# Adding two biases by matmuls of two rows in PSUM instead of by sums on GpSimd

### Which function is being tuned?

```python
h = relu(layernorm(x))
q, k, v = split(h @ Wq.T + bq), split(h @ Wk.T + bk), split(h @ Wv.T + bv)
attn = softmax(where(adj == 0, -inf, q @ k.T / sqrt(32)))
x = x + merge(attn @ v) @ Wo.T + bo
h = relu(layernorm(x))
deg = adj.sum(1)
x = x + deg * (h @ Wi.T + b) + adj @ (h @ Wj.T)
```

### What does the change do?

Both biases are scaled by 64 and split into a high and a low f16 row (`bias16`, partitions 0 and 1). A last matmul into each half of the bank of an output product, and into the message half of a message tile's bank, multiplies two rows of ones by these two rows. Since the message bank's second half is now m plus bias, the neighbours' sums carry the bias times the degree. The sums on GpSimd, the spread on ScalarE and their semaphores go.

```diff
+        bias16 = sb("bias16", [P, 2, D], F16)
+        ones16 = sb("ones16", [P, P], F16)
...
-        def add_own_bias(eng, r, order, tile):
-            i = r.plan.messages(tile)
-            eng.wait_ge(*r.count("ownbias", i))
-            eng.wait_ge(*r.count("relu", order + 1))
-            eng.tensor_tensor(base[:, tile, :], base[:, tile, :], own_bias[:, :], ALU.add).then_inc(r.sems["self"], 1)
...
         def own_terms(eng, r, tile):
             i = r.plan.messages(tile)
             eng.wait_ge(*r.count("m32", i))
-            eng.wait_ge(*r.count("self", i))
...
+            def add_bias(to, i):
+
+                return pe.matmul(to, ones16[0:2, :], bias16[0:2, i, :], start=False, stop=True)
...
             def output_product(r, m):
...
+                if r is ROUNDS[0]:
+                    pe.wait_ge(s_half, 1)
+                    pe.wait_ge(s_biaso, 1)
                 for t in range(2):
                     at = (2 * m + t) * P
                     for i, (o_part, w_part) in enumerate(TERMS):
                         for c in range(KC):
-                            mm = pe.matmul(bank[:, D * t:D * t + D], o16[:, o_part, c, at:at + P],
+                            pe.matmul(bank[:, D * t:D * t + D], o16[:, o_part, c, at:at + P],
                                            w16[:, w_part, c, WO:WO + D], start=(i + c == 0),
-                                           stop=(i == 2 and c == KC - 1))
+                                           stop=False)
+                    mm = add_bias(bank[:, D * t:D * t + D], 0)
                 mm.then_inc(r.sems["side"], 1)
...
             def messages(r, tile):
...
-                        mm = pe.matmul(bank[:, :], turned[:, h_part, tile % 2, c, :], w16[:, w_part, c, WI:WI + 2 * D],
-                                       start=(i + c == 0), stop=(i == 2 and c == KC - 1))
+                        pe.matmul(bank[:, :], turned[:, h_part, tile % 2, c, :], w16[:, w_part, c, WI:WI + 2 * D],
+                                  start=(i + c == 0), stop=False)
+                mm = add_bias(bank[:, D:2 * D], 1)
                 mm.then_inc(r.sems["side"], 1)
...
-            def spread_own_bias(r, tile):
-
-                i = r.plan.messages(tile)
-                if i > 1:
-                    act.wait_ge(*r.count("self", i - 1))
-                elif r.known("self", 0):
-                    act.wait_ge(*r.count("self", 0))
-                nc.scalar.activation(own_bias[:, :], bias_msg[:, :], ACT.Copy, scale=deg[:, tile:tile + 1]
-                                     ).then_inc(r.sems["ownbias"], 1)
...
-                nc.vector.scalar_tensor_tensor(out=bias_o[:, :], in0=o_ps[:, 0:D], scalar=1.0 / W_SCALE,
-                                               in1=bias_o[:, :], op0=ALU.mult, op1=ALU.add).then_inc(s_biaso, 1)
+                nc.vector.scalar_tensor_tensor(out=bias_o, in0=o_ps[:, 0:D], scalar=1.0 / W_SCALE,
+                                               in1=bias_o, op0=ALU.mult, op1=ALU.add).then_inc(s_bias32, 1)
+                dve.wait_ge(s_bias32, 1)
+                nc.vector.tensor_scalar(bias_hi, bias32, W_SCALE, None, ALU.mult).then_inc(s_bias16, 1)
+                dve.wait_ge(s_bias16, 1)
+                nc.vector.scalar_tensor_tensor(out=bias16[:, :, :], in0=bias32, scalar=W_SCALE, in1=bias_hi,
+                                               op0=ALU.mult, op1=ALU.subtract).then_inc(s_biaslo, 1)
+                dve.wait_ge(s_biaslo, 1)
+                nc.vector.tensor_copy(bias16[0:1, :, :], bias_hi[0:1, :, :]).then_inc(s_biaso, 1)
...
             def first_residual(r, m):
...
-                dve.wait_ge(*r.count("xbias", order + 1))
+                dve.wait_ge(*r.count(("x0", "x1")[(norm + r.plan.flip) % 2], 16 * (norm // 2 + 1)))
...
-            def x_bias(r, m):
-                norm = r.plan.norms.index(("tail", m))
-                pool.wait_ge(*r.count(("x0", "x1")[(norm + r.plan.flip) % 2], 16 * (norm // 2 + 1)))
-                if r is ROUNDS[0] and m == 0:
-                    pool.wait_ge(s_biaso, 1)
-                for t in range(2):
-                    op = nc.gpsimd.tensor_tensor(x_in[:, (norm + r.plan.flip) % 2, t, :], x_in[:, (norm + r.plan.flip) % 2, t, :], bias_o[:, :],
-                                                 ALU.add)
-                op.then_inc(r.sems["xbias"], 1)
```

More of the change, by code:

```diff
@@ L197, in totals @@
         out["ht"] = 16 * norms
-        out |= {n: tails for n in ("xbias", "x1done")}
-        out |= {n: 2 * tails for n in ("m32", "msghi", "msglo", "ownbias", "self", "base")}
+        out |= {n: tails for n in ("x1done",)}
+        out |= {n: 2 * tails for n in ("m32", "msghi", "msglo", "base")}
         if self.prev:
@@ L257, in gnn_kernel @@
         bias_qk = sb("bias_qk", [P, 2, KC], F32)
-        bias_o = sb("bias_o", [P, D], F32)
-        bias_msg = sb("bias_msg", [P, D], F32)
-        own_bias = sb("own_bias", [P, D], F32)
+        bias16 = sb("bias16", [P, 2, D], F16)
+        ones16 = sb("ones16", [P, P], F16)
         minus_half = sb("minus_half", [P, 2], F32)
@@ L299, in gnn_kernel @@
         adj16 = flat[:, NT * N:NT * N + N].bitcast(F16).rearrange("p (t n) -> p t n", t=2)
+        bias32 = base[:, 0:2, :]
+        bias_o = bias32[:, 0, :]
+        bias_hi = base[:, 2, :].bitcast(F16).rearrange("p (a c) -> p a c", a=2)
         bias_v = inv_unit[:, 0:KC]
@@ L328, in gnn_kernel @@
         s_biasps = sem("s_biasps")
+        s_bias32 = sem("s_bias32")
+        s_bias16 = sem("s_bias16")
+        s_biaslo = sem("s_biaslo")
         s_biaso = sem("s_biaso")
@@ L376, in gnn_kernel @@
             "vkept",
-            "xbias",
             "x1done",
@@ L381, in gnn_kernel @@
             "msglo",
-            "ownbias",
-            "self",
             "base",
@@ L399, in x1_of, with h_hi @@
             return base[:, 2 * m:2 * m + 2, :]
+        def h_hi(eng, r, order):
+            eng.wait_ge(*r.count("relu", order + 1))
+            if r.known("ht", order):
+                eng.wait_ge(*r.count("ht", 16 * order))
+            eng.tensor_copy(h16[:, 0, :, :], h32[:, :, :]).then_inc(r.sems["hhi"], 1)
         def h_lo(eng, r, order):
@@ L421, in copied, with message_hi @@
             return m32[:, plan.copies.index((kind, index)) % 2, :]
+        def message_hi(eng, r, tile):
+            eng.wait_ge(*r.count("m32", r.plan.messages(tile)))
+            eng.tensor_copy(msg16[:, tile, 0, :], copied(r.plan, "m", tile)[:, D:2 * D]).then_inc(r.sems["msghi"], 1)
         def message_lo(eng, r, tile):
@@ L619, in _ @@
                                  allow_slow_non_contiguous=True).then_inc(s_const, 16)
-                    for to, of in ((bias_o, b_o), (bias_msg, b_msg)):
-                        sp.dma_start(to[:, :], of.to_broadcast([P, D])).then_inc(s_const, 16)
+                    for i, of in enumerate((b_o, b_msg)):
+                        sp.dma_start(bias32[:, i, :], of.to_broadcast([P, D])).then_inc(s_const, 16)
             a_round(SETUP, -1)
@@ L963, in side @@
                     copy_sums(r, i)
-                for t in range(2):
-                    for order, job in r.plan.norms_at(s, t):
-                        if job[0] == "tail":
-                            spread_own_bias(r, 2 * job[1] + t)
                 for t in range(2):
@@ L1081, in negative_mean @@
                                                in1=rstd[:, at], op0=ALU.mult, op1=ALU.mult).then_inc(r.sems["negmean"], 1)
[L1083 to L1087, removed]
             def qk_hi(r, n, which):
@@ L1110, in first_residual @@
                 dve.wait_ge(*r.count("x1done", order + 1))
[L1112 to L1115, removed]
             def side(r, s):
@@ L1126, in side @@
                 for order, _ in r.plan.norms_at(s, r.plan.split):
-                    h_hi(r, order)
+                    h_hi(dve, r, order)
                     if not r.plan.own:
@@ L1138, in side @@
                 for tile in r.plan.piece_at(s, "m", 1):
-                    message_hi(r, tile)
+                    message_hi(dve, r, tile)
                     if not r.plan.own:
@@ L1223, in side @@
                         o_lo(pool, r, k)
-                for m in r.plan.piece_at(s, "o", -1):
-                    x_bias(r, m)
                 for order, _ in r.plan.norms_at(s, -6):
@@ L1235, in side @@
                         v_lo(r, n)
[L1236 to L1239, removed]
                 if r.plan.own:
@@ L1255, in a_round @@
                         repeat_inverse(r, k)
+            nc.gpsimd.memset(ones16[:, :], 1.0)
             nc.gpsimd.memset(minus_half[:, :], -0.5).then_inc(s_half, 1)
```

### What did one profiled run look like?

One profiled execution on the slowest core, in us unless ns is written; L12 is line 12 of the kernel. 1 busy time (PEld: TensorE's weight loads), 2 busy tenths in 40 slices (PEclk: granted clock), 3 DMA queues, 4 the chain that ended last, 5 costly groups with the idle time before them and its releaser, 6 DMA issues.

```text
span 1385.6 us, 33847 instructions
## 1 busy us (share of the span) xinstructions
PE 1263.4 (91%) x11846; PEld 861.0 (62%) x11846; DVE 1179.6 (85%) x2836; ACT 1123.6 (81%) x2170; POOL 833.2 (60%) x1200
## 2 busy tenths in 40 slices
PE   3589989899989999999999999899999999899987
PEld 2346655577656775577755776567755777556654
DVE  5489989888889888988898888888899888888873
ACT  4389988888888887888888888888888888788863
POOL 1035656766667656766667666676567666574462
PEclk9889999999999999999999999999999999999998
DMA  6656765656555765567656666556656675652331
GB/s 228 175 123 142 156 134 121 137 134 153 139 129 122 153 148 127 125 136 157 145 127 134 129 152 133 135 119 155 155 126 127 137 158 145 123 123 71 71 78 47
DMA packets 467848, 184.52 MB, mean 133 GB/s; under 512 B 361568, under 2 KB 458208, under 8 KB 467680
## 3 DMA queue, kind: packets, MB, share of 16 engines
q1 hardware_dynamic: 467680, 182.36, 58.1%
HBM read 64.82 MB, written 33.55 MB: 71 GB/s over the span
## 4 chain that ended last, share of the span: by engine, by line
PE 58%; DVE 13%; issue 9%; DMA 7%; ACT 5%; POOL 4%; SPq 3%; DVEq 0%; ACTq 0%; POOLq 0%
PE t_ps L661 15%; PE s_ps L650 11%; PE o_ps L683 9%; PE side_ps L796 7%; DMA h_t<-h 5%; PE side_ps L736 5%; PE side_ps L775 4%; DVE probs L1032 3%; PE side_ps L747 3%; PE o_ps L689 2%; DVE probs L1048 2%; ACT probs L853 2%; DVE probs_t L1039 2%; SPq L553 2%; POOL probs L1210 1%
## 5 line engine op out<-in xcount | busy, mean ns | idle before, releaser
L1032 DVE CUSTOM_DVE_ANT_0 probs<-s_ps,mask_add 128x1024 f32<-128x1024 f32 x504 | 614.6, 1220 | 135.3 <-PE s_ps L650 130.0
L853 ACT ACTIVATE probs<-probs,neg_max 128x1024 f32<-128x1024 f32 x504 | 580.9, 1153 | 142.3 <-DVE neg_max L1032 139.9
L1210 POOL TENSOR_TENSOR probs<-probs 128x256 f16<-128x256 f32 x504 | 348.0, 690 | 393.8 <-DVE probs L1048 393.8
L661 PE MATMUL t_ps<-ident,probs 128*128 128x128 f32 x3024 | 428.6, 276 | 42.1 <-ACT probs_t L859 23.3
L661 PEld LDWEIGHTS t_ps<-ident,probs 128*128 128x128 f32 x3024 | 354.0, 141 | 177.6 <-issue 53.3
L859 ACT COPY probs_t<-t_ps 128x512 f32<-128x512 f32 x512 | 295.0, 576 | 34.0 <-PE t_ps L661 28.3
L650 PE MATMUL s_ps<-k_op,q_op 128*128 128x512 f16 x1024 | 308.8, 384 | 9.7 <-DMA k_op<-qk_next 9.2
L683 PE MATMUL o_ps<-probs_t,v_op 128*32 128x256 f32 x3072 | 208.0, 389 | 7.0 <-DVE o L1061 6.9
L1039 DVE COPY probs_t<-t_ps 128x256 f32<-128x256 f32 x512 | 210.9, 412 | 2.0 <-PE t_ps L661 2.0
L1048 DVE CAST probs<-probs 128x256 f16<-128x256 f32 x504 | 178.5, 354 | 0.2 <-ACT probs L853 0.2
L650 PEld LDWEIGHTS s_ps<-k_op,q_op 128*128 128x128 f16 x1024 | 86.5, 98 | 100.6 <-issue 38.8
(11 more groups left out here) (89 smaller groups left out, 1346.4 us busy)
## 6 DMA issues: line engine op xcount, KB each, us to landing
x_in<-in_x SPq DMA_DIRECT2D x64, 256.0 KB, 3.2
qk_next<-qk SPq DMA_DIRECT2D x32, 256.0 KB, 2.6
probs_t<-probs SPq DMA_TRANSPOSE x512, 2.5
qk_other<-qk SPq DMA_DIRECT2D x32, 256.0 KB, 2.6
out<-base SPq DMA_DIRECT2D x32, 256.0 KB, 2.5
v_next<-m SPq DMA_DIRECT2D x24, 256.0 KB, 2.4
v_op<-v_next SPq DMA_DIRECT2D x16, 384.0 KB, 3.7
probs_t<-in_adj SPq DMA_DIRECT2D x8, 512.0 KB, 12.0
```

The lines of the kernel that those rows point to most:

```text
L661: mm = pe.transpose(t_ps[:, half, P * j:P * j + P], probs_of(u)[:, P * k:P * k + P], ident32[:, :])
L853: nc.scalar.activation(at, at, ACT.Exp, bias=neg_max[:, u:u + 1], scale=-1.0, accum_out=row_sum[:, u:u + 1]).then_inc(r.sems["exp"], 1)
L1032: nc.vector.tensor_tensor_reduce(out=probs_of(u), in0=s_ps[:, u % 2, :], in1=mask_add[:, 2 * qb + qt, :], scale=-1.0, scalar=3e38, op0=ALU ...
L1210: nc.gpsimd.tensor_tensor(probs16[:, u % 4, 1, :], probs_of(u)[:, KT * P:N], probs16[:, u % 4, 0, :], ALU.subtract).then_inc(r.sems["plo"], 1)
```

### How fast was the old version?

| what | value |
|---|---|
| time, median of 3 runs (lowest to highest) | 1388.84 us (1388.7 to 1391.35) |
| the profiled execution's own time | 1387.42 us |
| its span | 1385.6 us |
| busy PE, DVE, ACT, POOL | 91%, 85%, 81%, 60% |
| x plus `bias_o`, POOL, L1204 | 64 times, 45.5 us |
| `base` plus `own_bias`, POOL, L433 | 64 times, 47.1 us |
| spread of `own_bias`, ACT, L942 | 64 times, 32.5 us |
| granted TensorE clock, mean | 0.985 of full speed |

### What did the forecast say?

The prediction took TensorE to bound the kernel where the change acts. It summed 1388.8 + 14 (columns) + 5 (tiling) - 8 (removed work) = 1400 us, with 1388 to 1414 as the range.

### Faster or slower?

Slower: a run takes 0.73% more time than it did.

The changed kernel takes 1400.64 us (median of 6 runs, 1394.6 to 1407.15) against 1389.24 us of the kernel before in its 6 runs. The ratio is 1.0073, with a 95% interval of 1.0043 to 1.0104: slower by 0.7%.

A forecast was written before the change was run, and what follows sets the result against it.

The forecast's parts named there:

- TensorE bounds the kernel: Between 180 and 1310 us TensorE is almost back to back; what is put into its stream mostly lengthens the run.
- 14 us of columns: In TensorE's stream, 128 added bias matmuls of 256 f16 columns, 0.109 us each, cost 14 us.
- there may be a cost at the change: Two-row bias matmuls between matmuls of 128 may change the array's tiling: up to 14 us more, counted as 5.
- Together 8 us come back.: Removed GpSimd and ScalarE work on the path: 4.2 us of VectorE's deviation waits plus 4 us of ScalarE copy delays.
- 4 us from ScalarE: The spread bias, 0.5 us in 64 steps, delays ScalarE copies for which TensorE waits 17.9 us; 4 us counted.
- The other side: Bias matmuls fill TensorE's gaps, no tiling charge, some 25 us recovered against 14 added: about 1378 us; chance of faster 0.18.

### Why the sum came out and two of its terms did not

The main cause of the 0.7% is the price of 128 matmuls of two rows in TensorE's nearly full stream: without these matmuls the changed kernel took 1369.48 us, so they cost 31.2 us, against 19.6 us that the removals on GpSimd and ScalarE gave back (1389.03 to 1369.48). Two thirds of the price is not arithmetic. With the same matmuls over all 128 rows, zeros in all but two, the kernel took 1379.95 us, 20.7 us less than the changed kernel and 0.7% faster than the kernel before.

- **That TensorE bounds the kernel and additions to its stream mostly lengthen it.** Right for the additions: about three quarters of them reached the end. The 128 matmuls over all rows cost 10.5 us (1379.95 - 1369.48), where 14 us of columns were counted; the two-row ones 31.2 us, where their stretches in the chain of waits add up to 41. But TensorE is not the only bound: a sum taken off GpSimd alone shortened the kernel by 18.7 us.
- **That "there may be a cost at the change" of tiling, counted with 5 us.** This is the first term that was mis-sized. The chain shows 0.1 us going to two rows and 0.11 coming back, which is 27 us for all 128 bias matmuls; 20.7 of them reached the end. The warning row had been read: two score matmuls behind matmuls of 128 rows and 32 columns took 0.54 instead of 0.43 us. But it was taken as a possibility for one side of the stretch, at most 14 us, and then cut to a third. A change of tiling is paid on both sides: one matmul of 512 columns and two rows took 0.32 us where its columns need 0.22, and those behind it 0.11 us more. The page TensorEngine Tiling (Array Packing) of the Trainium skill, section Key Properties, states that changing the tiling mode drains TensorE; these traces agree, with 0.21 us for there and back. They show besides that the weight load of a two-row matmul starts with it and not, as with 128 rows, 0.10 us ahead of it beside the matmul in front.
- **"Together 8 us come back."** This is the second mis-sized term: 19.6 us came back. The place was right: leaving out the sum of x and bias alone gave 18.7 us and removed VectorE's wait for the deviation. The size was read from the row of the wait itself, 4.2 us. Moving one of these sums a step earlier, with nothing left out, gave 9 us. In each of seven rounds VectorE had waited 0.61 us, and its next instruction, the product for the negative mean, then took 0.62 us beside GpSimd where it takes 0.15 with the sum moved: 7.5 us in all where the row of the wait shows 4.2. TensorE's wait for the copies that VectorE makes later fell with it from 14.0 to 7.0 us. The other half of the 18.7 us stays open. A cast on VectorE beside the sum took 0.54 us instead of 0.28; the page SBUF — State Buffer of the Trainium skill, section Who interferes with whom, states that VectorE's casts in its two-port modes and GpSimd take turns on one pair of ports. The trace agrees for that cast, which ended 0.15 us behind the sum, though its row names no mode, and what it is worth in the end was not measured.
- **4 us from ScalarE.** Alone, leaving out the spread bias and its sum gave 7.9 us; with the sum of x gone too it added about 1 us (1370.29 to 1369.48), which the runs cannot tell from nothing. With both gone TensorE waited 22.3 us for the transposed h, against 15.9 with only the sum of x gone: part of what is saved may turn into this other wait.
- **The other side, about 1378 us, if no tiling were charged.** This is nearly what the kernel with bias matmuls over all 128 rows took, 1379.95 us: 10.5 us of cost and 19.6 back, where 14 and 25 had been counted.

That the forecast of 1400 us met 1400.64 so closely is luck, because the two errors had opposite signs: 12 us too little for the matmuls (19 instead of 31) and 12 us too little for what comes back (8 instead of 20).

### What carries over to other kernels?

A matmul of two rows among full ones was paid here by its columns and by two changes of tiling; where TensorE has little idle time, fill the rest of the rows with zeros, which took the same columns without the changes. A row of waits is not what removing the wait is worth: here the instruction behind the wait was longer too, and 9 us came back for 4.2 us of waiting. Before moving work to TensorE, look whether its place on the other engine is the trouble: with one sum moved by a step (1380.80 us), the kernel before was 0.7% faster with no change of engines, as much as the bias matmuls over 128 rows gave (1379.95 us).

### What did the runs show of the hardware?

A change of tiling between 128 rows and two cost about 0.1 us in each direction at a granted clock of 1.00, and no more with more columns in the matmul between (0.21 us extra with 256 columns and with 512). The weight load of a two-row matmul did not run ahead beside the matmul in front (the load queue sat idle for 42.4 us ahead of the 128 of them, and for 1.4 us with 128 rows). A cast of 128x256 from f32 to f16 on VectorE took 0.54 us instead of 0.28 while GpSimd added two 128x256 f32 tiles. A small product on VectorE (128x2) took 0.62 us instead of 0.15 beside another sum on GpSimd, in seven rounds of seven.
